# Output projection, routing and scatter in one stage of seven-tile batches, in a graph layer with a mixture of experts

### What is the reference?

```python
x_norm = _layernorm(x, ln_g, ln_b)              # x is itself layer-normed before the graph layer
q, k, v = x_norm @ Wq.T + bq, x_norm @ Wk.T + bk, x_norm @ Wv.T + bv
dk = silu(edge_attr @ Wdk.T + bdk)              # 100000 x 256
dv = silu(edge_attr @ Wdv.T + bdv)
attn = jnp.sum(q[dst] * k[src] * dk, axis=1)
attn = silu(attn) * _cosine_cutoff(edge_weight)
msg = v[src] * dv * attn[:, None]
agg = jax.ops.segment_sum(msg, dst, num_segments=N)     # dst is sorted
x2 = x + (xt0 + agg @ Wo.T + bo)                # xt0: the layer-normed x

xt = _layernorm(x2)
logits = xt @ Wr + br
top_p, top_idx = jax.lax.top_k(softmax(logits), 2)
weights = top_p / top_p.sum(axis=-1, keepdims=True)
xn = layernorm(xt)
xe = xn[None] * ln_g[:, None, :] + ln_b[:, None, :]     # per expert
h = gelu(einsum('end,edh->enh', xe, W1) + b1)           # 256 -> 1024
y = einsum('enh,ehd->end', h, W2) + b2                  # 1024 -> 256
out = x2 + (weights * y of the two chosen experts).sum
```

### Which lines change?

- Front stage: weights are loaded ahead of x and folded ahead of the row moments; the block ranges are spread over the partitions by TensorE (a product with the identity) instead of through DRAM; a chunk's table goes out apart from its metas, at step 3 of the next chunk instead of step 0 (tile list) and 4 (store); `agg` is set to zero by ScalarE instead of GpSimd.
- Edge stage: the weights' staging uses the last buffers of `kv_in`, so that the first gathers need not wait for them.
- Stages 4, 5 and 6 become one. Each expert gets a fixed region of `slot_x` (REGION = 28 groups of 256 rows), so that a batch of seven tiles (BT) can be placed as soon as the batches ahead of it are counted (`carry`). The bias bo enters through a matmul. GpSimd splits the first two experts' weights, in pieces, and then scatters. Instead of filling all of `slot_x` with zeros only the tail behind each expert's last row is filled.
- Expert stage: group g is found by a table (`group_i`); h and xe stay in PSUM and are changed in place; the results are added to `out` itself, whose rows the merged stage has set, and the copy at the end goes. Rows of padding are dropped by a bounds check.

The diff, cut to its core:

```diff
+BT = 7
+NB = NT // BT
+REGION = -(-NT * P // G256) + 3
+PIECES = 4
+PIECE = KC * D // PIECES
...
-                for k in range(7):
-                    sp.dma_start(xt[:, k * G:(k + 1) * G, :], x_rows[:, k * G:(k + 1) * G, :]).then_inc(s_x[k], 16)
                 sp.dma_start(wqkv[:, :, :], a["wqkv_t"].rearrange("(c p) n -> p c n", p=P)).then_inc(s_w, 16)
                 sp.dma_start(g_col[:, :], a["gnn_g"]).then_inc(s_w, 16)
                 sp.dma_start(b_col[:, :], a["gnn_b"]).then_inc(s_w, 16)
                 sp.dma_start(bias_in[:, :], a["bqkv"]).then_inc(s_bin, 16)
+                for k in range(7):
+                    sp.dma_start(xt[:, k * G:(k + 1) * G, :], x_rows[:, k * G:(k + 1) * G, :]).then_inc(s_x[k], 16)
...
-                def store_chunk(k):
-                    sp.wait_ge(meta_copied, k + 1)
-                    sp.dma_start(meta_cols[ds(k * HALVES_CH, HALVES_CH)].rearrange("h p m -> p h m"),
-                                 meta_out[:, :, :, :].rearrange("p h k u -> p h (k u)")).then_inc(chunk_stored, 16)
+                def store_tiles(k):
+                    sp.wait_ge(tiles_given, k + 1)
                     sp.dma_start(rel_rows[ds(k * CH, CH), :], rel_b[0:CH, :]).then_inc(chunk_stored, 16)
                     with nc.allow_non_contiguous_dma(reason="one number a partition"):
                         for m in range(2):
                             sp.dma_start(item_tab[m, ds(k * CH, CH)].unsqueeze(1), tab_out[0:CH, m:m + 1]) \
                                 .then_inc(chunk_stored, 16)
...
+                    if not (isinstance(c, int) and c == 0):
+                        if u == 3:
+                            store_tiles(c - 1)
+                        elif u == 4:
+                            store_metas(c - 1)
...
-                pool.wait_ge(s_res, 16 * NT)
-                pool.memset(agg, 0.0).then_inc(s_const, 1)
...
-                act.wait_ge(s_blocks, 1)
-                for k in range(2):
-                    with nc.allow_non_contiguous_dma(reason="a column of seven numbers a partition"):
-                        act.dma_start(range_rows[k].rearrange("(c p) -> p c", p=P), block_f[:, k, :]) \
-                            .then_inc(s_rng_st, 16)
-                act.wait_ge(s_rng_st, 32)
-                act.dma_start(ranges[:, :, :], range_rows[:, 0:ET].unsqueeze(0).to_broadcast([P, 2, ET])) \
-                    .then_inc(s_rng, 16)
...
+                act.wait_ge(s_res, 16 * NT)
+                act.sem_inc(gate, 1)
+                for k in range(7):
+                    act.activation(agg[:, k * G * D:(k + 1) * G * D], ones[:, 0:1].to_broadcast([P, G * D]), ACT.Copy,
+                                   scale=0.0).then_inc(agg_blank, 1)
...
+                def fold_weights():
+                    dve.wait_ge(s_w, 48)
+                    dve.wait_ge(s_const, 4)
+                    for k in range(DC):
+                        dve.tensor_scalar(b_rep[:, k, :], ones[:, :], b_col[:, k:k + 1], None, ALU.mult) \
...
                 tile_ranges()
+                fold_weights()
                 for k in range(7):
+                    if k == 1:
+                        block_ranges()
+                    elif k == 4:
+                        item_counts()
                     dve.wait_ge(s_x[k], 16)
                     with dve.Fori(k * G, (k + 1) * G) as t:
                         dve.bn_stats(stats[:, ds(t, 1), :].rearrange("p a b -> p (a b)"), agg[:, ds(t * D, D)]) \
                             .then_inc(s_stats, 1)
-                    if k == 4:
-                        block_ranges()
-                    elif k == 5:
-                        item_counts()
+                dve.wait_ge(s_bias_mm, 1)
+                dve.tensor_copy(bias_all[:, :], proj[:, 0, 0:3 * D]).then_inc(s_bias, 1)
                 dve.wait_ge(s_stats, NT)
                 c = Chain(dve, s_chain)
...
-                def keep_tiles(k):
+                def keep_tiles(link):
+                    link(dve.tensor_copy(tab_kept[:, :], tab_i[:, :]))
+                def give_tiles(k):
                     dve.wait_ge(chunk_stored, 64 * k + 64)
-                    dve.tensor_copy(tab_out[:, :], tab_i[:, :])
-                    dve.tensor_copy(rel_b[0:CH, :], metas[0:CH, 1, :]).then_inc(metas_made, 1)
+                    dve.tensor_copy(tab_out[:, :], tab_kept[:, :])
+                    dve.tensor_copy(rel_b[0:CH, :], metas[0:CH, 1, :]).then_inc(tiles_given, 1)
...
+                pe.wait_ge(s_const, 4)
+                pe.wait_ge(s_blocks, 1)
+                for k in range(2):
+                    for i in range(FULL + 1):
+                        mm = pe.matmul(proj[:, k, i * P:(i + 1) * P], block_f[:, k, i:i + 1].to_broadcast([P, P]),
+                                       ident[:, :], start=True, stop=True)
+                    mm.then_inc(s_rng, 1)
+                pe.wait_ge(s_meets, 1)
+                bias_products()
...
+            Z_LAG = BT + 2
+            TOP_AT = 2 * BT + 2
+            RANK_AT = TOP_AT + 1
+            SLOT_AT = TOP_AT + 2
+            ROW_LAG = TOP_AT + 3
+            SLOTS = NT + ROW_LAG
...
+                def load_res(b):
+                    sp.dma_start(res_in[:, b % 2, :, :],
+                                 res_table[b * BT * P:(b + 1) * BT * P, :].rearrange("(t p) d -> p t d", p=P)) \
+                        .then_inc(res_landed[b % 2], 16)
+                sp.dma_start(wo[:, :, :], a["wo_t"].rearrange("(c p) n -> p c n", p=P)).then_inc(small4, 16)
+                sp.wait_ge(s_bo, 2)
+                sp.dma_start(bo_in[0:2, :], a["bo"].to_broadcast([2, D])).then_inc(bo_landed, 16)
+                sp.dma_start(sel[0:2, :], a["part_sel"]).then_inc(bo_landed, 16)
+                load_res(0)
+                load_weights(sp, 0, first_landed)
+                sp.dma_start(wr[:, :, :], a["wr"].rearrange("(c p) e -> p c e", p=P)).then_inc(small4, 16)
+                sp.dma_start(br[:, :], a["br"].to_broadcast([P, NE])).then_inc(small4, 16)
+                load_res(1)
...
+                for b in range(NB):
+                    sp.wait_ge(x2_made, (b + 1) * BT)
+                    sp.dma_start(out[b * BT * P:(b + 1) * BT * P, :].rearrange("(t p) d -> p t d", p=P),
+                                 agg[:, b * BT * D:(b + 1) * BT * D].rearrange("p (t d) -> p t d", d=D)) \
+                        .then_inc(out_set, 16)
+                    if b + 2 < NB:
+                        load_res(b + 2)
+                    if b == 1:
+                        sp.wait_ge(first_split, 4 * PIECES)
+                        load_weights(sp, 1, first_landed)
+                sp.wait_ge(tails_known, 1)
+                sp.wait_ge(zero_made, 1)
+                for e in range(NE):
+                    row = sp.value_load(free_i[0:1, e:e + 1], min_val=e * REGION * G256,
+                                        max_val=e * REGION * G256 + NT * P)
+                    for k in range(3 if e == NE - 1 else 1):
+                        sp.dma_start(slot_x[ds(row + k * G256, G256), :].rearrange("(p k) d -> p (k d)", p=P),
+                                     zero[:, :]).then_inc(tails_set, 16)
+                sp.wait_ge(tails_set, 16 * (NE + 2))
...
+                for e in range(2):
+                    pool.wait_ge(first_landed, 32 * e + 32)
+                    for m, (hi, lo) in enumerate(flat_parts(e)):
+                        for k in range(PIECES):
+                            cols = slice(k * PIECE, (k + 1) * PIECE)
+                            pool.tensor_copy(hi[:, cols], raw[m][:, cols]).then_inc(first_split, 1)
+                            pool.wait_ge(first_split, 4 * PIECES * e + (2 * (m * PIECES + k) + 1))
+                            pool.tensor_tensor(lo[:, cols], raw[m][:, cols], hi[:, cols].bitcast(F32), ALU.subtract) \
+                                .then_inc(first_split, 1)
+                for t in range(NT):
+                    b, u = t // BT, t % BT
+                    if u == 0:
+                        pool.wait_ge(slots_made, b + 1)
+                        pool.sem_inc(gate4p, 1)
+                    pool.wait_ge(xn_made, t + 1)
+                    pool.sem_inc(gate4p, 1)
+                    for k in range(2):
+                        pool.indirect_dma_start(slot_x, bass.IndirectOffsetOnAxis(ap=slot_i[:, t, k:k + 1], axis=0),
+                                                xn[:, b % 2, u, :], None).then_inc(scattered[t % (2 * BT)], 16)
...
+                def copy_sums(t):
+                    act.wait_ge(turned4, t + 1)
+                    act.sem_inc(gate4, 1)
+                    slot_free(act, prod_made, max(t - 1, 0))
+                    act.sem_inc(gate4, 1)
+                    act.activation(agg_t[:, t % 2, :], tp[:, t % 2, 0:D], ACT.Copy).then_inc(copied4, 1)
...
+                def row(t):
+                    if t >= 2 * BT:
+                        act.wait_ge(scattered[t % (2 * BT)], 32 * (t // (2 * BT)))
```

(217 more changed lines are left out.)

598 lines of the change are left out of this document (214 added, 384 removed).

### What does the profiler show before the change?

One profiled execution on the slowest core, in us unless ns is written; L12 is line 12 of the kernel. 1 busy time (PEld: TensorE's weight loads), 2 busy tenths in 40 slices (PEclk: granted clock), 3 DMA queues, 4 the chain that ended last, 5 costly groups with the idle time before them and its releaser, 6 DMA issues. The chain is left out here.

```text
span 2627.8 us, 62050 instructions
## 1 busy us (share of the span) xinstructions
PE 2157.3 (82%) x13532; PEld 1690.8 (64%) x13533; DVE 1923.0 (73%) x5485; ACT 1392.8 (53%) x2628; POOL 1478.9 (56%) x1509
## 2 busy tenths in 40 slices
PE   0766289999999999999999997750089999999895
PEld 0555166666666666666666665650089999899895
DVE  6555389999999999999999996552046566656653
ACT  0444067777777777776777762332244544454452
POOL 0333377777778877787878875007714345424421
PEclk9878699999999999999999998755589999999897
DMA  4346277777777777777777873327222333333234
GB/s 128 93 103 103 58 218 229 225 231 224 228 233 228 229 229 230 227 234 225 232 227 233 232 209 104 161 115 257 104 70 42 77 74 71 62 58 73 33 49 126
DMA packets 286563, 412.92 MB, mean 157 GB/s; under 512 B 75931, under 2 KB 214825, under 8 KB 286294
## 3 DMA queue, kind: packets, MB, share of 16 engines
q0 software_dynamic: 93120, 268.16, 36.6%
q1 hardware_dynamic: 184262, 137.22, 18.8%
q10 hardware_dynamic: 9152, 7.23, 1.3%
HBM read 341.05 MB, written 77.82 MB: 159 GB/s over the span
## 5 line engine op out<-in xcount | busy, mean ns | idle before, releaser
L942 POOL DMA_INDIRECT kv_in<-kv_table,src_i x864 | 822.2, 952 | 256.3 <-issue 240.0
L1084 DVE TENSOR_TENSOR kv_in<-kv_in,dkv 128x1024 f32<-128x1024 f32 x432 | 525.7, 1217 | 13.2 <-ACT dkv L984 13.0
L1048 PE MATMUL agg_ps<-kv_in,onehot 128*128 128x256 f32 x1728 | 476.2, 398 | 11.0 <-DVE agg L1125 8.5
L984 ACT ACTIVATE dkv<-dkv 128x1024 f32<-128x1024 f32 x432 | 435.1, 1007 | 81.9 <-PE dkv L1022 76.2
L1644 POOL DMA_INDIRECT acc<-weighed,row_i x106 | 167.8, 1583 | 426.5 <-DVEq L1826 398.6
L1048 PEld LDWEIGHTS agg_ps<-kv_in,onehot 128*128 128x128 f32 x1728 | 293.4, 189 | 82.8 <-issue 42.1
L1752 ACT ACTIVATE h<-h_ps,b_cols 128x256 f32<-128x256 f32 x424 | 176.0, 466 | 313.9 <-PE h_ps L1704 313.6
L1112 DVE CUSTOM_DVE_ANT_0 kv_in<-kv_in,q_ps 128x256 f32<-128x256 f32 x864 | 325.6, 413 | 5.1 <-PE q_ps L1038 4.6
L1037 PE MATMUL q_ps<-q_hi,onehot_t 128*128 x864 | 269.6, 334 | 15.0 <-issue 8.5
L1037 PEld LDWEIGHTS q_ps<-q_hi,onehot_t 128*128 128x128 f32 x864 | 162.6, 188 | 175.2 <-issue 175.2
L1102 DVE TENSOR_SCALAR onehot<-iota_free,meta_in,factor 128x128 f32<-128x128 f32 x864 | 269.8, 372 | 0.2
(11 more groups left out here) (255 smaller groups left out, 4687.4 us busy)
## 6 DMA issues: line engine op xcount, KB each, us to landing
rel_in<-rel_rows SPq DMA_DIRECT2D x216, 128.0 KB
ea_in<-in_edge_attr_t SPq DMA_DIRECT2D x864, 32.0 KB
slot_x<-zero SPq DMA_DIRECT2D x16, 952.0 KB, 15.2
xs<-slot_x SPq DMA_DIRECT2D x55, 272.0 KB, 3.1
kv_in<-kv_table,src_i POOLq DMA_INDIRECT x864
kv_table<-kv_out SPq DMA_DIRECT2D x49, 256.0 KB
w_raw<-in_w POOLq DMA_DIRECT2D x12, 1024.0 KB
agg<-in_x SPq DMA_DIRECT2D x7, 896.0 KB, 16.0
```

The source lines that it names most:

```text
L942: pool.indirect_dma_start(kv_in[:, u, :], None, kv_table, bass.IndirectOffsetOnAxis(ap=src_i[:, h, u:u + 1], axis=0)) \
L984: act.activation(dkv[:, p % 3, :, :], dkv[:, p % 3, :, :], ACT.Silu).then_inc(dkv_silu[p % 3], 1)
L1048: mm = pe.matmul(agg_ps[:, 0:D], onehot[:, p % 3, k, :], kv_in[:, 2 * p + k, D:2 * D], start=(k == 0), stop=(k == 1))
L1084: dve.tensor_tensor(kv, kv, dkv[:, p % 3, :, :], ALU.mult).then_inc(kv_made[p % 3], 1)
```

### How long did it take before?

| | us |
|---|---|
| time before, median of 3 | 2620.28 (2618.7 to 2627.96) |
| the profiled execution's own time | 2629.49 |
| its span in the trace | 2627.8 |
| PE busy | 2157.3 (82%) |
| DVE busy | 1923.0 (73%) |
| POOL busy | 1478.9 (56%) |
| ACT busy | 1392.8 (53%) |

### What was predicted before the run?

The prediction took the kernel as a row of stages with barriers, each stage's loss being the whole's. 2620 - 49 (front) - 103 (middle) - 20 (end) = 2448 us, stated as 2440 for a few more in front; range 2385 to 2500.

### Did it help?

The kernel now needs 5.2% less time.

| | before | after |
|---|---|---|
| time, median of 4 | 2624.12 us | 2486.98 us (2485.14 to 2487.97) |
| ratio | | 0.9479 (95% interval 0.946 to 0.9497) |
| span of the profiled execution | 2627.8 us | 2485.7 us |
| PE busy | 2157.3 us | 2165.7 us |

The account below looks back on a forecast made before the run.

Parts of the forecast that it names:

- Front: Stages ahead of the edge sums: 49 us less, from two terms; a few more us were allowed without a term.
- The loads and the folding of weights ahead of x: Front: VectorE's wait until 72.98 us for the bias product and the folding behind it go, about 14 us.
- The waits for the store of a small table: Front: the table leaves one step earlier and is taken three later, so some six waits go, about 35 us.
- Middle: Last edge sum to first load of the expert stage: 222 us instead of 325, so 103 us gone.
- The pace: Merged stage: 182 us kept for output projection, logits and routing, or 3.7 us a tile, with scatters overlapped.
- VectorE's chained steps for a batch: Merged stage: some 50 steps for each batch of seven, about 14 us, beside the batch's tiles.
- Lag and last scatters: Merged stage: 18 slots of lag and the last batch's 14 scatters add 40 us together to the pipe.
- The end: Merged stage, last scatter to the experts' first load: the 222 us had no term for it.
- a danger that a batch's steps might run in turn with the tiles: Merged stage: 325 us again; with the PSUM cost 2763 us in all; chance of slower 0.03.
- Expert stage: TensorE-bound stage behind the merged one: left alone by the change, no gain counted.
- the danger (4 us of TensorE in each group): Expert stage: activations in PSUM might cost TensorE 4 us in each of 53 groups, 212 us; part of the slower case.
- End: Behind the last scatter: direct output removes the copy to the output, about 20 us.

### Why was the prediction right in its time, and which steps failed?

The forecast was 2440 us with a range of 2385 to 2500, and 2487 us were measured: faster, as said, and in the range, but by 137 us where 180 were forecast (172 by its terms, and 8 more for the front without a term). The main cause of the measured gain is that the 325 us between edges and experts became 270, together with a front stage 51 us shorter. In the stage between, 98 scatters at 1.27 us or more each stood wholly behind the output projection and the routing; now 56 of them run beside these, and from the last tile's add to the first load of the experts it is 68 us, where 143 us lay between the first scatter and that load. That is read from the two traces; no run put the scatters back behind. That the time lies in the range is in part luck: the expert stage, for which no gain was forecast, gave 21.9 us, and without it the kernel would have taken some 2509 us.

**Front, forecast 49 us, measured 51: right in sum, by terms that made up for each other.** The loads and the folding of weights ahead of x were put at 14 us, and the first projection came 20.7 us earlier (62.6 us instead of 83.4). The waits for the store of a small table, six in number, were put at 35 us; they were 38.2 us and went altogether, but the loop over the tiles lost only 22.1 us, as VectorE then waited 19.2 us for the store of k and v, which the wait for the table had covered. With the table put back in its old place alone the kernel took 13.9 us more and its loop 15.8 us. Another 8.2 us came between the last projection and the first edge sum, which the forecast had not counted.

**Middle, forecast 103 us, measured 55.5: the step that failed.** The forecast was a stage of 222 us: 182 us for the 49 tiles at the pace of the old output projection and routing, and 40 us for the slots of lag and the last batch's 14 scatters. The stage took 269.8 us, 48 us more: 20 in the start and the adds together, 15 in the lag, 13 at the end. By terms:
- The pace, put at 182 us, was nearly met (183.8 us for the 49 adds), but not as assumed. VectorE's chained steps for a batch were to run beside its tiles. They are short, as said (12.0 us in the fourth batch, where 14 were said), but while VectorE works through them, ScalarE stands waiting for their result with the next tile's copy queued behind that wait, and TensorE stands for the copy: 4.45 us at the variances and 5.46 us at the logits in the fourth batch, 8.9 to 10.1 us in each of the steady ones, of which 1.28 us each time is the load of a function table. So a steady batch takes 30.8 us where the forecast's pace is 26, and only the first 15 tiles, which took 29 us, made up for it: that the term came out right is luck. In the run in which ScalarE only copied the next tile's sums ahead of those waits, a batch took 26.6 us, the 49 adds 163.1 us and the kernel 2465.8 us in all, 21 us less. That is the cause shown for the length of a batch; TensorE's work alone (about 20 us busy in each, partly at the lower clock) does not set it. The Trainium skill, page ScalarE: Activation LUTs, section What ACT_TABLE_LOAD costs, gives about 1283 ns for the load itself; the trace agrees, with 1.28 us.
- The start: the first add comes 17.7 us behind the last edge sum. In the kernel before it came after 10.6 us, which the 182 us hold. Two small loads for the router stand in the queue behind 2 MB of weights; issued ahead, they gave 8.4 us.
- Lag and last scatters were put at 40 us together; 14 scatters are 18 of them, which leaves 22 us for 18 slots of lag (the code has 19). The lag measured 37.4 us, from the last tile's add to the first scatter of the last batch; the 14 scatters then took 18.0 us, as said. In that stretch GpSimd makes the 28 scatters of the two batches before, some 36 us at 1.27 us each, and comes free within 0.4 us of the last batch's slots; so an earlier last batch would need both to be shorter, which was not tried. With half as many scatters again, 62 us of GpSimd's work, the kernel took only 22 us more, nearly all of it in this tail; the scatters do not pace the batches.
- The end was put at nothing: 12.9 us lie between the last scatter and the first load of the experts. There were 11.6 us of the kind before, which the forecast's 325 us hold and its 222 us do not.

The forecast had named as a danger that a batch's steps might run in turn with the tiles; in these two waits of each batch they do.

**Expert stage, said to be left alone, measured 21.9 us shorter.** The forecast named the move of h and xe (the experts' activations) to PSUM only as the danger (4 us of TensorE in each group) and it was the contrary. At each change of expert GpSimd splits 2 MB of weights, and VectorE's subtractions h_lo and x_lo (the remainders of h and xe behind their rounded parts) with both operands in SBUF, on which TensorE waits, took up to 5.02 us for 0.69 us of work; with one operand in PSUM they keep 0.69 us. TensorE's waits for them fell from 36.0 to 12.6 us, and 10.2 us came back as waits for the load of a group's rows. With h and xe put back into SBUF the kernel took 2542.2 us, 55 us more. That is more than the whole gain of the loop. The change also reads the tags (gate weights and row numbers) of the next group later, behind the subtractions, and the next load waits for that reading: the loop takes 725 us with SBUF operands and late tags, 675.5 with PSUM and early, 667 with PSUM and late, and 689 in the kernel before, which has SBUF and early but differs in other edits too. With only the tags read early again the kernel took 8 us more. So late tags gain with PSUM operands; that they lose with SBUF ones is read from the comparison with the kernel before. The Trainium skill, page SBUF — State Buffer, section Who interferes with whom, says that a VectorE instruction with two SBUF inputs contends with a GpSimd instruction that reads SBUF, that one with at most one SBUF input, outside the two-port modes, does not, and that a copy can enter such a mode. By that rule, h_lo and x_lo are free after the change and the tags' copy, from SBUF to SBUF, need not be; the trace agrees, with 0.69 us against 3.04 us.

**End, forecast 20 us, measured 20.7.** The scatter straight into the output left 7.2 us behind the loop, instead of 27.8.

**Edge stage, forecast no change, measured 6.9 us longer** (1238.8 to 1245.7 us), and alike, 1245.3 to 1247.3, in the other runs of changed kernels. VectorE, busy 98% of that time, stood 7.7 us in 41 pieces just ahead of its adds to `agg` with nothing in the trace that it waited for, and 0.3 us in one piece before. What makes these pieces was not tried: it stays open.

### What carries over to other kernels?

When stages are merged, the new pace is not the old stages' sum: follow one batch through the in-order queue of every engine and ask what stands behind each wait; here one copy moved ahead of two waits gave 21 us at no cost. A wait that is taken away may have covered another, as the table's store covered that of k and v, so price it by what comes next and not by its own length. And where GpSimd works on SBUF, an operand of VectorE left in PSUM can keep it out of the way (55 us here with the late tags), but it changes what the order of the other small steps is worth: the same late copy gained 8 us with PSUM operands, and with SBUF ones the loop was 36 us longer than in the kernel before, which copies early.

### What did the runs show of the hardware?

- A copy of 128x32 elements, 0.17 us by itself, took 3.04 us beside GpSimd's split of weights, and the load that waited for it was issued only behind it. It ended at 2002.55 us, as GpSimd's subtraction did (2002.51); the next to be held up, 128x2 elements with two SBUF inputs, took 1.30 us and ended at 2004.37, as GpSimd's cast did (2004.35). So its own size does not show in the time of a held-up instruction, but the rest of the other engine's does (GpSimd's were 1.9 to 4.6 us long).
- ScalarE's gelu took 446 ns writing to PSUM and 466 ns writing to SBUF, and its rounding of 128x512 elements 599 ns read from PSUM and 632 ns from SBUF: working in place in PSUM cost ScalarE nothing.
- The granted clock in the merged stage was 0.72 in a batch. In the fourth batch, behind waits of 4.45 and 5.46 us, it was 0.50 from 1688 to 1692 us and from 1700 to 1704, and 1.00 from 1707 to 1713: the two levels, 1.2 and 2.4 GHz. TensorE's four matmuls of a product took 1.91 us in the first two stretches and 1.02 us in the third. So each of these stalls was paid twice, in the wait and in the slower tiles behind it.
